# State-space rows: two of the four time blocks of the injection are scaled on ScalarE and turned back by transposes on TensorE, in place of products with scaled identities

## The edit

The times of a row come in four blocks of 128. For the first two, ScalarE now scales the transposed product itself, `scaled = duT * B`, 128x512 in one instruction, and TensorE turns each 128x128 part back by a transpose. The last two blocks are done as before, so each of the two `bd` buffers holds two diagonals in place of four. ScalarE waits for the four blocks of `duT` of a batch, which it writes itself, before that batch's rows.

```diff
+    SCALED = 2
...
-        bd = [sb(f"v_bd{s}", [P, NT, P], stack=st) for s in range(2)]
+        bd = [sb(f"v_bd{s}", [P, NT - SCALED, P], stack=st) for s in range(2)]
+        scaled = [sb(f"v_sc{s}", [P, SCALED, C], stack=st) for s in range(2)]
...
                     for tt in range(NT):
-                        mm = pe.matmul(ps_d[k % FILLS][:, tt * P:tt * P + P],
-                                       duT[m // NS % 2][:, tt, c * P:c * P + P], bd[m % 2][:, tt, :], start=True, stop=True)
+                        there = ps_d[k % FILLS][:, tt * P:tt * P + P]
+                        if tt < SCALED:
+                            pe.transpose(there, scaled[m % 2][:, tt, c * P:c * P + P], ident[:])
+                        else:
+                            mm = pe.matmul(there, duT[m // NS % 2][:, tt, c * P:c * P + P], bd[m % 2][:, tt - SCALED, :],
+                                           start=True, stop=True)
                     mm.then_inc(v_f, 1)
...
                     act.wait_ge(v_bt, ZERO + b + 1)
+                    act.wait_ge(v_dt, ZERO + (b + 1) * NC)
                     for n in range(NS):
                         m = b * NS + n
                         if m >= 2:
                             act.wait_ge(v_f, ZERO + (m - 1) * NC)
-                        for tt in range(NT):
-                            ins = act.activation(bd[m % 2][:, tt, :], ident[:], ACT.Copy, scale=bT[b % 2][:, tt, n:n + 1])
+                        for tt in range(SCALED):
+                            act.activation(scaled[m % 2][:, tt, :], duT[b % 2][:, tt, :], ACT.Copy,
+                                           scale=bT[b % 2][:, tt, n:n + 1])
+                        for tt in range(SCALED, NT):
+                            ins = act.activation(bd[m % 2][:, tt - SCALED, :], ident[:], ACT.Copy,
+                                                 scale=bT[b % 2][:, tt, n:n + 1])
                         ins.then_inc(v_bd, 1)
```

## The program it belongs to

```python
delta   = softplus(dt @ dtproj_w.T + dtproj_b)
deltaA  = exp(delta[..., None] * A)
deltaBu = delta[..., None] * Bm[:, :, None, :] * u[..., None]     # the injection
h = deltaA * h + deltaBu                                          # for every time step
y = sum over n of h * Cm  + u * D_skip
```

## Baseline

| | |
|---|---|
| time, median of 3 runs | 2568.64 us (2562.91 to 2575.65) |
| profiled execution | 2568.73 us; span 2567.2 us |
| busy over the span | PE 84%, DVE 66%, ACT 40%, POOL 21% |
| first and last start of a scan of the rows | 1767.0 and 2207.3 us |
| from 1800 to 1875 us | PE 68.52, DVE 53.96, ACT 49.99, POOL 45.39 us busy, granted clock 0.95 |
| from 2160 to 2215 us | PE 49.88, DVE 45.91, ACT 33.28, POOL 49.99 us busy, granted clock 0.97 |

### Profiler output for the unedited kernel

One profiled execution on the slowest core, in us unless ns is written; L12 is line 12 of the kernel. 1 busy time (PEld: TensorE's weight loads), 2 busy tenths in 40 slices (PEclk: granted clock), 3 DMA queues, 4 the chain that ended last, 5 costly groups with the idle time before them and its releaser, 6 DMA issues. The chain is left out here.

```text
span 2567.2 us, 35362 instructions
## 1 busy us (share of the span) xinstructions
PE 2156.2 (84%) x12358; PEld 1256.9 (49%) x12359; DVE 1683.1 (66%) x2210; ACT 1026.3 (40%) x2027; POOL 536.4 (21%) x321
## 2 busy tenths in 40 slices
PE   0579999975999979999899999696999989598872
PEld 0245554542544445555555566564666667343331
DVE  8699999982043148778788831224677678548866
ACT  1266666662120024344344422116656577432220
POOL 0000000000014510110100000552666668400000
PEclk9989999986999989999999999897999999799886
DMA  2513130303003353552442221640111111301001
GB/s 94 193 50 124 34 132 26 116 26 135 0 1 115 147 180 132 191 188 92 168 167 97 98 74 57 215 139 26 34 39 34 38 35 51 120 17 33 17 0 33
DMA packets 115053, 222.46 MB, mean 87 GB/s; under 512 B 11760, under 2 KB 28656, under 8 KB 114928
## 3 DMA queue, kind: packets, MB, share of 16 engines
q1 hardware_dynamic: 95216, 152.58, 17.6%
q0 software_dynamic: 19712, 68.17, 7.6%
HBM read 140.89 MB, written 79.82 MB: 86 GB/s over the span
## 5 line engine op out<-in xcount | busy, mean ns | idle before, releaser
L1736 DVE TENSOR_TENSOR_SCAN v_h<-v_dA,bank 128x512 f32<-128x512 f32 x256 | 298.0, 1208 | 111.5 <-PE bank L1506 105.3
L1429 POOL TENSOR_TENSOR v_hC<-v_h,v_c 128x2048 f32<-128x2048 f32 x64 | 296.3, 4631 | 205.8 <-DVE v_h L1736 205.8
L1200 PE MATMUL bank<-wg,xgT 128*128 x640 | 213.4, 478 | 28.1 <-DMA wd<-in_WdT 28.1
L1221 PE MATMUL bank<-wd,hT 128*128 (+1 forms) x480 | 221.2, 596 | 10.6 <-DVE hT L1295 10.4
L1206 PE MATMUL bank<-wu,xgT 128*128 x640 | 203.1, 460 | 0.0
L1200 PEld LDWEIGHTS bank<-wg,xgT 128*128 128x128 f32 x640 | 125.6, 197 | 122.9 <-issue 74.7
L1657 ACT ACTIVATE v_dA<-v_delta,v_A 128x512 f32<-128x512 f32 x256 | 163.3, 710 | 5.0 <-DVE v_h L1736 5.0
L1506 PEld LDWEIGHTS bank<-v_bd,v_duT 128*128 128x128 f32 x1024 | 130.9, 206 | 52.0 <-DVE v_h L1736 25.7
L655 ACT ACTIVATE prob<-bank,nmax 128x128 f32<-128x128 f32 (+3 forms) x256 | 131.5, 530 | 42.2 <-DVE nmax L731 42.1
L1506 PE MATMUL bank<-v_bd,v_duT 128*128 128x128 f32 x1024 | 140.7, 295 | 9.1 <-ACT v_bd L1645 8.3
L1206 PEld LDWEIGHTS bank<-wu,xgT 128*128 128x128 f32 x640 | 116.0, 191 | 51.4 <-issue 0.7
(11 more groups left out here) (310 smaller groups left out, 3969.0 us busy)
## 6 DMA issues: line engine op xcount, KB each, us to landing
Xe_scratch<-zeros SPq DMA_DIRECT2D x16, 1280.0 KB, 11.7
xg<-Xe_scratch SPq DMA_DIRECT2D x80, 256.0 KB, 2.8
Ye_scratch<-ys SPq DMA_DIRECT2D x80, 256.0 KB, 2.0
v_c<-C_scratch SPq DMA_DIRECT2D x64, 256.0 KB, 3.1
wg<-in_WgT POOLq DMA_DIRECT2D x16, 704.0 KB, 5.7
wu<-in_WuT POOLq DMA_DIRECT2D x16, 704.0 KB, 7.0
wkb_f<-in_f SPq DMA_DIRECT2D x32, 256.0 KB, 2.7
wd<-in_WdT POOLq DMA_DIRECT2D x16, 512.0 KB, 7.4
```

The lines of the kernel that those rows point to most:

```text
L1200: mm = pe.matmul(ps_g[p][:, 0:I], xgT[p][:, c, :], wg[:, bass.ds(par * GW + c * I, I)], start=c == 0, stop=c == NC - 1)
L1221: mm = pe.matmul(ps_y[:], hT[p][0:w, j, :], wd[0:w, bass.ds(par * DW + j * C, C)], start=j == 0, stop=j == len(IJ) - 1)
L1429: pool.tensor_tensor(hC[m % 2][:], h[m % 2][:], ring[m % RING][:].rearrange("p (o t) -> p o t", o=1).to_broadcast([P, NC, T]), ALU.mult).t ...
L1736: dve.tensor_tensor_scan(h[m % 2][:, c, :], dA[m % 2][:, c, :], ps_d[k % FILLS][:], 0.0, ALU.mult, ALU.add).then_inc(v_h, 1)
```

## Expected

TensorE was taken to bound the rows. Last batch -4, convolution, projection and first-transpose rows -24, rows in between -4 and softplus rows +6 summed to -26 us, so about 2542 us, range 2520 to 2562.

## Timing with the edit

Change in run time: -1.6%.

The changed kernel took 2530.27 us (median of 4 runs, 2523.21 to 2534.75) against 2572.14 us for the kernel before in the same comparison: a ratio of 0.984, 95% interval 0.9803 to 0.9877, some 41 us less. The forecast was 2542 us. The profiled execution took 2523.21 us, its span is 2521.6 us; that of before took 2568.73 us.

A forecast was written before the change was run, and what follows sets the result against it.

The forecast's parts named there:

- The main cause: All rows: TensorE bounds them, its fills (3.84 us) and add-up (1.14 us) running back to back, a row every 4.84 us.
- The price of a transpose: TensorE's fills: one transpose costs between 0.10 and 0.15 us, against 0.24 us for the product it replaces.
- TensorE sheds: TensorE in all 64 rows: 0.7 to 1.1 us less work per row, 45 to 70 us in all.
- What reaches the end: Whole kernel: not all TensorE sheds ends on the path; the terms sum to -26 us, about 2542 us.
- Rows led by TensorE: Roughly eight rows per batch with convolution, projections and first transposes: 24 rows gain about 1 us each.
- the rows in between: Rows between those led by TensorE and those with softplus: some 4 us more gained.
- The softplus rows: About four rows of each of three batches, ScalarE already the busier engine: 0.5 us lost per row, 6 us.
- the 0.6 us forecast: ScalarE's turn per row: 0.6 us more, as two copies come and two diagonals go.
- The last batch: Its 16 rows can fall only from 4.84 us to the scan's 4.58, about 4 us in all.
- The strongest other side: ScalarE becomes every row's chain; 64 rows lose about 0.4 us each, about 2590 us; slower by over 0.5%: 0.08.
- 4.4 was forecast: ScalarE's row of 1.28 + 2.56 us becomes about 4.4, with gaps 4.7, just under the row's 4.84.

## Review

### Why the prediction was right, and where its sum was off

**The main cause was named and holds.** TensorE was the bound of the rows, and the change makes its fills (the four instructions that bring a tile's injection into its bank) shorter. Against 2563.50 us for the kernel before on the same chip, TensorE's half alone (two blocks of four turned by transposes, ScalarE still making four diagonals) took 2521.78 us, a ratio of 0.9839; ScalarE's half alone (its copies made, all blocks still multiplied) took 2565.26 us, 1.0005; the whole change gave 0.984. With one product of four simply left out and no transposes the kernel took 2529.41 us, 0.9862. The gain follows the time that the fills hold TensorE, in the main whatever makes them shorter.

**The price of a transpose was right.** It was put at 0.10 to 0.15 us against 0.24 us for a product. In the changed kernel the starts of fills follow one another by 0.66 and 0.72 us where a fill had taken 0.94; less two products of 0.24 that leaves 0.09 to 0.12 us per transpose. TensorE sheds about 1.0 us per row, some 64 us over 64 rows, of the 45 to 70 us forecast.

**What reaches the end was put too low: 26 us forecast, 41 us measured (32 to 51 by the interval).** In the profiled executions the rows took 37.9 us less. Laid beside the terms of the forecast:
- Rows led by TensorE were to gain 28 us: 24 rows with convolution, projections and the first transposes at 1 us each, and 4 us for the rows in between. The 15 rows with convolution and projections gained 19.0 us and the 18 rows between the logarithm and the next convolution 13.4 us, 32.3 us together. At a granted clock of 1.00 a convolution row went from 8.60 to 7.60 us, so the size per row was right; some 5 us of the 32.3 are the clock's, which was lowered in fewer rows in this execution.
- The softplus rows were to lose 0.5 us each, 6 us, since ScalarE was taken to be their bound already. They gained 2.1 us (23.01 to 22.31 us for four in the second batch, as much in the others). This is the term that was most off, by 8 us. ScalarE's turn in such a row had taken 5.43 us, while the rows took 5.70 us, in all but the last of them with TensorE busy all through. The copies lengthen the turn to 6.07 us, by the 0.6 us forecast, but that counts only from where TensorE's row had stood: two of the four rows gained 0.7 us each before ScalarE held the rest up, and two, at 6.07 us, lost 0.4 us each. With ScalarE's half alone the four still took 23.01 us, with TensorE's half alone 20.4.
- The last batch was forecast about rightly: 4 us; 12 of its rows took 55.86 us in place of 58.08, so 2.5 to 3 us for the batch.
- Two places had no term. The row with the logarithm became 0.4 us longer in each batch, and the first two rows of the stage 2.2 us shorter.

ScalarE's turn in the softplus rows is read from the start of its first operation in one row to that in the next, before and then after (start us, length us, engine, line, operation):

```profile
1953.00 0.67 ACT L1610 ACTIVATE v_delta<-bank,v_cvec 128x512 f32<-128x512 f32 x1
...
1958.43 0.67 ACT L1610 ACTIVATE v_delta<-bank,v_cvec 128x512 f32<-128x512 f32 x1
```

```profile
1932.52 0.67 ACT L1617 ACTIVATE v_delta<-bank,v_cvec 128x512 f32<-128x512 f32 x1
...
1938.59 0.67 ACT L1617 ACTIVATE v_delta<-bank,v_cvec 128x512 f32<-128x512 f32 x1
```

Part of the difference is luck: the clock's 5 us, and 2.9 us at the logarithm and the row after it that came with ScalarE's half alone too. Without these the rows gained some 30 us, an estimate nearer to the forecast than the 41 us are.

**Outside the rows.** The profiled executions differ by 45.5 us, 8.4 us of it before the first scan of the rows (1767.0 and 1758.6 us). An addition in the second layer already begins at 679.0 us before and at 671.2 us after, in code that the change does not touch; in the four kernels of the experiments it begins at 670.8 to 676.1 us. So these us are taken as scatter between executions, not as a gain of the change.

**Where the rest of TensorE's 64 us went.** 38 us left the rows. In the last batch four fills of 0.69 us and 1.09 us for the add-up would let TensorE do a row in some 3.85 us, an estimate; a row takes 4.655 us, since VectorE's scans and GpSimd's product are busy for 54.3 and 54.4 of 55.86 us. About 13 of the 16 us shed there do not reach the time. In the row with the logarithm TensorE waits 5.2 us for ScalarE's diagonals in the first batch, and that row did not get shorter (13.30 to 13.70 us); it took 13.7 us without the copies too, so they are not the reason.

**The strongest other side did not come.** ScalarE was to become the chain of every row and cost 0.4 us in each. Its turn did grow from 3.84 to 4.6 us (1.34, 0.68 and 2.56 us; 4.4 was forecast), but it stays under the 4.655 us of a row, and its copies alone changed nothing that the times resolve (1.0005).

In the profiled execution with ScalarE's half alone the rows spanned 433.7 us against 440.3 in that of before, while the timed ratio shows no gain. The rows show where the 6.6 us lie: 3.2 us are rows at a lowered clock, which cost 10.9 us there and 14.2 us before, and 2.9 us are the row with the logarithm and the one after it, 18.6 us together in each batch where they had taken 19.4 to 19.9. Whether that second part is a gain of some 3 us is below what the ratio resolves. What makes the clock fall in one row and not in another stays open.

### What to carry to other kernels

When one engine runs back to back, work that moves to an engine with idle time is worth what the first engine sheds, up to the next engine's busy time: read that limit from each stretch by itself, since here it was 1 us per row beside convolutions and 0.2 us in the bare rows. A product with a scaled identity does two jobs, scaling and turning; in float32 the product here cost more than twice the transpose (0.24 us against 0.09 to 0.12), so if another engine has room for the scaling, the transpose is cheaper. Before a row is given to an engine as its bound, compare the length of each engine's turn with the row: over the softplus rows ScalarE was busy for 22.81 of 23.01 us and TensorE for 21.44, and still it was TensorE that set the 5.70 us of a row, since ScalarE's turn of 5.43 us ran ahead. And compare rows at the same granted clock.

### What the runs showed of the hardware

- A float32 transpose of 128x128 is one record where a product is two, with a weight load of 141 ns against 192. Its record lasts 273 ns (median), but in a chain it holds TensorE for about 0.10 us. The Trainium skill, "TensorE: Matmul & The Clock Gate", Part 4: PE-mode transpose, gives about 275 ns for a bf16 transpose within a kernel; the record here agrees for float32, and the pace is what the sum needs.
- A ScalarE copy with a scale, 128x512 float32 from SBUF to SBUF, takes 0.71 us alone and two in a row 1.33 us; 0.6 had been taken from a copy out of a bank.
- VectorE's sum and product of 128x2048 (delta, then delta times u) and GpSimd's product hold each other up here. Before, the sum ran first, 2.27 us, and GpSimd's product, started 0.25 us after it, took 6.40 in place of 4.55 us; VectorE's product behind it took 6.43 us. After, GpSimd came first, the sum took 5.25 us and the product 2.29:

```profile
1857.28 2.27 DVE L1714 TENSOR_TENSOR v_delta<-v_relu,v_delta 128x2048 f32<-128x2048 f32 x1
...
1857.53 6.40 POOL L1429 TENSOR_TENSOR v_hC<-v_h,v_c 128x2048 f32<-128x2048 f32 x1 [1.16 <-DVE v_h L1736]
...
1859.65 6.43 DVE L1725 TENSOR_TENSOR v_relu<-v_delta,v_u 128x2048 f32<-128x2048 f32 x1
```

```profile
1839.39 4.52 POOL L1432 TENSOR_TENSOR v_hC<-v_h,v_c 128x2048 f32<-128x2048 f32 x1 [1.52 <-DVE v_h L1748]
...
1840.81 5.25 DVE L1726 TENSOR_TENSOR v_delta<-v_relu,v_delta 128x2048 f32<-128x2048 f32 x1 [1.58 <-ACT v_delta L1624]
...
1846.16 2.29 DVE L1737 TENSOR_TENSOR v_relu<-v_delta,v_u 128x2048 f32<-128x2048 f32 x1
```

Here the first fence is of the kernel before and the second of the changed one, timelines of the first batch. In each, the later of two overlapping operations ends about its own length after the earlier one: in the first, VectorE's product ends at 1866.08, 2.15 us after GpSimd's at 1863.93. The Trainium skill, "SBUF — State Buffer", SBUF: two separate sides, calls the port that the two share an exclusive lock, for VectorE operations with two inputs in SBUF against a GpSimd operation that reads SBUF; the traces agree with the lengths above. It is not what the gain comes from: with ScalarE's half alone the product is at 2.29 us as well, and the ratio is 1.0005.
